# Moving scans, W1, an exponential, the marking of long rows and a LayerNorm operation of a sparse graph attention layer to other places

**Profiler page.** How to read it: one execution, slowest core, us unless ns; L and a number is a source line. 1 busy time by engine, 2 the same in 40 slices (tenths; PEclk the granted TensorE clock), 3 DMA queues, 4 the chain that set the end, 5 groups by cost and what they waited for, 6 DMA issues and landing times.

```text
span 302.5 us, 4737 instructions
## 1 busy us (share of the span) xinstructions
PE 252.8 (84%) x1508; PEld 217.6 (72%) x1508; DVE 223.5 (74%) x307; ACT 168.5 (56%) x486; POOL 153.4 (51%) x177
## 2 busy tenths in 40 slices
PE   8996999250899998988987699599999599998690
PEld 7442477140899997987976699589999499987480
DVE  0975914979078999999998998909899996975201
ACT  1133536921408788678679357956583647752531
POOL 6400047777726766766766467726778772000001
PEclk9999899756559999999999799959999989999897
DMA  6999668888971866856956435603382621000000
GB/s 212 366 401 404 217 212 252 266 252 263 319 259 24 274 165 207 276 148 230 289 150 224 119 79 159 165 30 98 116 302 80 180 75 31 20 1 17 20 21 16
DMA packets 31560, 52.45 MB, mean 173 GB/s; under 512 B 7017, under 2 KB 12909, under 8 KB 31419
## 3 DMA queue, kind: packets, MB, share of 16 engines
q1 hardware_dynamic: 18328, 27.54, 28.7%
q0 software_dynamic: 10480, 19.86, 21.2%
q10 hardware_dynamic: 2726, 4.73, 4.2%
HBM read 60.70 MB, written 6.42 MB: 222 GB/s over the span
## 4 chain that ended last, share of the span: by engine, by line
PE 37%; DVE 28%; issue 10%; DMA 9%; ACT 6%; SPq 5%; POOL 3%; POOLq 0%; DVEq 0%; ACTq 0%
PE psum L653 11%; PE psum L667 9%; DMA adj_ring<-in_adj_dram 8%; DVE idx L1114 7%; PE psum L635 6%; DVE prod L1185 4%; DVE pv L1241 4%; SPq L364 4%; DVE sc L1196 4%; PE psum L643 3%; PE psum L589 3%; POOL gath L475 2%; PE psum L612 2%; ACT adj_ring L979 2%; ACT hid L899 1%
## 5 line engine op out<-in xcount | busy, mean ns | idle before, releaser
L475 POOL DMA_INDIRECT gath<-kv_table,idx x112 | 114.6, 1023 | 71.9 <-issue 54.9
L653 PE MATMUL psum<-h_t,w 128*128 128x128 f32 x544 | 71.8, 287 | 4.9 <-ACT h_t L967 4.9
L653 PEld LDWEIGHTS psum<-h_t,w 128*128 128x128 f32 x544 | 69.3, 203 | 6.5 <-ACT h_t L967 5.5
L667 PE MATMUL psum<-w,hid 128*128 128x256 f32 x272 | 63.7, 387 | 3.5 <-ACT hid L899 3.5
L667 PEld LDWEIGHTS psum<-w,hid 128*128 128x128 f32 x272 | 51.4, 194 | 10.4 <-ACT hid L899 3.7
L635 PE MATMUL psum<-eye,pv 128*128 128x128 f32 x288 | 39.3, 297 | 15.8 <-DVE pv L1241 15.8
L635 PEld LDWEIGHTS psum<-eye,pv 128*128 128x128 f32 x288 | 36.1, 155 | 17.8 <-issue 11.0
L852 ACT ACTIVATE squares<-adj_ring,minus_half 128x2048 f16<-128x2048 int32 x16 | 31.9, 1995 | 23.6 <-DVE gath L1106 13.5
L899 ACT ACTIVATE hid<-psum,b_fold 128x128 f32<-128x128 f32 x136 | 38.8, 368 | 9.7 <-PE psum L653 9.3
L1196 DVE TENSOR_REDUCE sc<-prod 128x64 f32<-128x2048 f32 x17 | 38.9, 2286 | 0.6
L1241 DVE TENSOR_TENSOR pv<-gath,psum 128x2048 f32<-128x2048 f32 x16 | 36.6, 2287 | 1.6
(11 more groups left out here) (148 smaller groups left out, 287.4 us busy)
## 6 DMA issues: line engine op xcount, KB each, us to landing
adj_ring<-in_adj_dram SPq DMA_DIRECT2D x64, 256.0 KB, 7.0
kv_table<-gath ACTq DMA_DIRECT2D x16, 256.0 KB, 5.2
gath<-kv_table SPq DMA_DIRECT2D x13, 256.0 KB, 2.9
w<-in_w_dram SPq DMA_DIRECT2D x8, 256.0 KB, 5.5
out_dram<-outs SPq DMA_DIRECT2D x16, 128.0 KB, 2.9
gath<-kv_table,idx POOLq DMA_INDIRECT x112, 4.2
xt<-in_x_t_dram SPq DMA_DIRECT2D x3, 512.0 KB, 8.4
wkvq<-in_w_kvq_dram SPq DMA_DIRECT2D x3, 256.0 KB, 3.5
```

The costliest lines, as they stand in the source:

```text
L475: pool.indirect_dma_start(dst, None, table, bass.IndirectOffsetOnAxis(ap=ids, axis=0), bounds_check=N - 1, oob_is_err=False).then_inc(done ...
L653: last = mm(bank[FF1_BANK + f // HALF_FB][:, bass.ts(f % HALF_FB, P)], w1[:, k, bass.ts(f, P)], h1_t[:, k], start=f % HALF_FB == 0 and k = ...
L667: last = mm(dst, hid[:, f], w2[:, f], start=False, stop=f == FB - 1, skip_group_check=True)
```

**Timings so far.**

| what | before |
|---|---|
| median time | 304.07 us (303.89 to 304.31) |
| the profiled execution: time, span | 304.36 us, 302.5 us |
| TensorE (matmul) busy | 252.8 us, 84% |
| VectorE busy | 223.5 us, 74% |
| ScalarE busy | 168.5 us, 56% |
| GpSimd busy | 153.4 us, 51% |
| mean granted TensorE clock | 0.909 |
| third scan of the adjacency starts | 25.93 us |
| last K\|V copy starts | 37.88 us |
| first products of position 0 start | 52.45 us |
| products of position 2 start | 84.94 us |
| TensorE starts the sum over slots of position 8, 9, 11, 12, 14, 15 | 168.85, 181.46, 209.11, 219.41, 245.65, 257.06 us |

**Task.**

```python
mask = adj + eye(n)
q, k, v = (h @ Wq.T + bq), (h @ Wk.T + bk), (h @ Wv.T + bv)      # 8 heads of 32
scores = where(mask == 0, -1e9, q . k / sqrt(32))
ctx = softmax(scores) @ v
h1 = layer_norm(h + ctx @ Wo.T + bo, ln1_g, ln1_b)
ff = relu(h1 @ W1.T + b1) @ W2.T + b2
h2 = layer_norm(h1 + ff, ln2_g, ln2_b)
```

**Change tried.**

- K|V copies: three scans, not five, stand among them; scans 3 and 4 follow the copies, and their checks stand among the copies of Q. The biases are split into parts by GpSimd, not VectorE. The adjacency of tile 4 is loaded behind Wo.
- W1 is loaded before the adjacency of tile 6, and b2 is folded with it in position 0, ahead of the projection, not in position 1.
- LN2's second operation (times the root, plus the bias) is split for positions 0 to 8: ScalarE scales by the root, GpSimd adds the bias. `half` has two buffers.
- The long rows: VectorE makes the one-hot marks by one comparison in step 9; ScalarE made them by 16 squares and a relu in step 10. They are scanned in step 12, not 13, and their values are summed in two halves.
- ScalarE's exponential comes before the relus from step 9 on.

The core of the diff; declarations and the fallback for dense inputs are left out.

```diff
 WARM = 10
+POOL_OUTS = 8
...
-AHEAD = 8
+AHEAD = 9
+EARLY_SCANS = {3: 0, 7: 1, 11: 2}
...
             sp.dma_start(wkvq[:, :, 2 * D:3 * D], rows[:, :, 2 * D:3 * D]).then_inc(q_weights_in, 16)
-            for t in range(2, 5):
-                load_adj(t)
-            sp.dma_start(wo[:, :, 0:D], w_o.rearrange("(k p) n -> p k n", p=P)).then_inc(wo_in, 16)
             sp.dma_start(ln1_cols[:], ln1_columns).then_inc(wo_in, 16)
             sp.dma_start(bias_blocks[:], bias_row[:, 3 * D:5 * D].rearrange("o (a p) -> (o a) p", p=P)).then_inc(wo_in, 16)
+            load_adj(2)
+            load_adj(3)
+            sp.dma_start(wo[:, :, 0:D], w_o.rearrange("(k p) n -> p k n", p=P)).then_inc(wo_in, 16)
             sp.dma_start(b1[:], b_1).then_inc(w1_in[0], 16)
+            load_adj(4)
             for r in range(TABLE_PARTS):
                 sp.wait_ge(table_written[r], 16 * T // TABLE_PARTS)
             load_adj(5, paced=True)
-            load_adj(6, paced=True)
             for c in range(4):
                 if c >= 2:
                     sp.wait_ge(w1_in[c % 2], 16 * (c // 2 + 1 - c % 2))
                 sp.dma_start(w1[:, c // 2, bass.ts(c % 2, FF // 2)],
                              w_1.rearrange("(k p) n -> p k n", p=P)[:, c // 2, bass.ts(c % 2, FF // 2)]).then_inc(w1_in[c % 2], 16)
-            load_adj(7, paced=True)
+            load_adj(6, paced=True)
             for c in range(4):
...
+            load_adj(7, paced=True)
+            load_adj(8, paced=True)
...
+            pool.wait_ge(biases_in, 48)
+            g.tensor_copy(b_hi, b_raw).then_inc(bias_step, 1)
+            pool.wait_ge(bias_step, 1)
+            g.tensor_tensor(b_rest, b_raw, b_hi, ALU.subtract).then_inc(bias_step, 1)
+            pool.wait_ge(bias_step, 2)
+            g.tensor_copy(b_mid, b_rest).then_inc(bias_step, 1)
+            pool.wait_ge(bias_step, 3)
+            g.tensor_copy(bias_parts[0:32, :], b_hi[0:32]).then_inc(bias_step, 1)
+            g.tensor_copy(bias_parts[32:64, :], b_mid[32:64]).then_inc(bias_step, 1)
+            g.tensor_tensor(bias_parts[64:96, :], b_rest[64:96], b_mid[64:96], ALU.subtract).then_inc(bias_step, 1)
...
+            def ln2_shift(p):
+                r = p % OUT_RING
+                wait_alone(pool, out_scaled, p + 1)
+                g.tensor_tensor(outs[:, r], outs[:, r], ln2[:, 1], ALU.add).then_inc(out_ready, 1)
...
+                if 0 <= j - 3 <= POOL_OUTS:
+                    ln2_shift(j - 3)
+                if j == LONG - 5:
                     long_own()
+                elif j == LONG - 4:
+                    long_first(range(4))
                 elif j == LONG - 3:
-                    long_first(range(SLOTS))
+                    long_first(range(4, 8))
...
-                if t == T // 2:
+                if t == 4:
...
-                pe.wait_ge(weighed, p + 1)
                 parts = [p % 2] if tile_of(p) is not None else [0, 1]
-                for k in range(KD):
-                    for a in parts:
+                for a in parts:
+                    if tile_of(p) is None and a == 0:
+                        pe.wait_ge(long_half_weighed, 1)
+                    else:
+                        pe.wait_ge(weighed, p + 1)
+                    for k in range(KD):
...
-                if p == 1:
-                    pe.wait_ge(w1_in[0], 48)
-                    pe.wait_ge(w1_in[1], 32)
-                    fold_b2()
...
+                    pe.wait_ge(w1_in[0], 48)
+                    pe.wait_ge(w1_in[1], 32)
+                    fold_b2()
...
-                elif p == SCANNED_BY + 2:
+                elif p == SCANNED_BY + 1:
...
-                if t >= 3 and t % 2 == 1 and t < 13:
-                    check((t - 3) // 2)
+                if t in EARLY_SCANS:
+                    check(EARLY_SCANS[t])
...
                 q_copy(t)
+                if t in (3, 7):
+                    check(3 if t == 3 else 4)
...
+            def ln2_scale(p):
+                r = p % OUT_RING
+                act.wait_ge(half2, p + 1)
+                act.wait_ge(rstd_ready, p + 3)
+                if p >= OUT_RING:
+                    act.wait_ge(stored[r], 16 * stores_of(r, p))
+                af(outs[:, r], half[:, p % 2], ACT.Copy, scale=rstd[:, (p + 3) % 2, 1:2]).then_inc(out_scaled, 1)
...
-            def mark_places():
-                act.wait_ge(place_coded, 1)
-                act.wait_ge(checked, T)
-                for t in range(T):
-                    last = af(place_sq[:, t], col_no[:, 0:P], ACT.Square, bias=place_code[:, t:t + 1])
-                last.then_inc(place_squares, 1)
-                act.wait_ge(place_squares, 1)
-                af(onehot, place_sq, ACT.Relu, bias=ones[:, 0:1], scale=-1.0).then_inc(onehot_ready, 1)
...
+                if SCANNED_BY < j < LONG:
+                    exponent(j)
...
-                elif j == SCANNED_BY + 3:
+                elif j == SCANNED_BY + 2:
...
-                if j < LONG:
+                if j <= SCANNED_BY:
...
+                if 0 <= j - 3 <= POOL_OUTS:
+                    ln2_scale(j - 3)
...
-                if j == SCANNED_BY + 2:
-                    mark_places()
...
             h1_copy(LONG - 1)
+            exponent(LONG)
             spread_2(LONG - 2)
-            exponent(LONG)
...
-                if t >= 3 and t % 2 == 1 and t < 13:
-                    scan((t - 3) // 2)
+                if t in EARLY_SCANS:
+                    scan(EARLY_SCANS[t])
             dve.wait_ge(wo_in, 48)
             v.tensor_reduce(wo[:, :, D], wo[:, :, 0:D], AX.X, ALU.add).then_inc(wo_sums_ready, 1)
+            scan(3)
+            scan(4)
             dve.wait_ge(biases_turned, 1)
             v.tensor_copy(bias_cols[:], bank[FF2_BANK][:, 0:2 * KD]).then_inc(bias_cols_ready, 1)
             dve.wait_ge(bias_cols_ready, 1)
             v.tensor_tensor(h1_shift[:], ln1_cols[:, KD:2 * KD], b2_cols, ALU.add).then_inc(h1_shift_ready, 1)
-            for t in range(5, EARLY):
-                scan(t)
+            scan(5)
...
+                    if tile_of(p) is None and a == 0:
+                        last.then_inc(long_half_weighed, 1)
...
-                if p >= 1:
-                    dve.wait_ge(out_ready, p)
-                v.scalar_tensor_tensor(out=half[:], in0=bank[FF2_BANK + p % 2][:, 0:D], scalar=minus_mean[:, (p + 1) % 2, 1:2], in1=ln2[:, 0],
+                if 2 <= p <= POOL_OUTS + 2:
+                    dve.wait_ge(out_scaled, p - 1)
+                elif p >= 2:
+                    dve.wait_ge(out_ready, p - 1)
+                v.scalar_tensor_tensor(out=half[:, p % 2], in0=bank[FF2_BANK + p % 2][:, 0:D], scalar=minus_mean[:, (p + 1) % 2, 1:2], in1=ln2[:, 0],
...
-            def code_places():
+            def mark_places():
                 dve.wait_ge(places_copied, 1)
-                v.scalar_tensor_tensor(out=place_code[:], in0=places[:], scalar=float(N), in1=marks[:],
+                v.scalar_tensor_tensor(out=place_code[:], in0=places[:], scalar=float(N), in1=minus_marks[:],
                                        op0=ALU.subtract, op1=ALU.mult).then_inc(place_coded, 1)
+                dve.wait_ge(place_coded, 1)
+                dve.wait_ge(checked, T)
+                v.tensor_tensor(onehot, col_no[:, 0:P].unsqueeze(1).to_broadcast([P, T, P]),
+                                place_code[:].unsqueeze(2).to_broadcast([P, T, P]), ALU.is_equal).then_inc(onehot_ready, 1)
...
-                if j >= 3:
+                if j - 3 > POOL_OUTS:
+                    if j - 4 == POOL_OUTS:
+                        wait_alone(dve, out_ready, j - 3)
                     ln2_out(j - 3)
...
                 elif j == SCANNED_BY + 1:
-                    code_places()
-                elif j == LONG - 3:
+                    mark_places()
+                elif j == LONG - 4:
                     scan_long()
```

More of the change, by code:

```diff
@@ L120, in build @@
         hid = sb("hid", [P, FB, P])
-        half = sb("half", [P, D])
+        half = sb("half", [P, 2, D])
         outs = sb("outs", [P, OUT_RING, D])
@@ L140, in build @@
         marks = sb("marks", [P, T])
+        minus_marks = sb("minus_marks", [P, T])
         run = sb("run", [P, 2, 2 * T])
@@ L160, in build @@
         onehot = adj_ring[:, 1, 0:N // 2].bitcast(F16).rearrange("p (t n) -> p t n", t=T)
-        place_sq = adj_ring[:, 4, 0:N // 2].bitcast(BF16).rearrange("p (t n) -> p t n", t=T)
         long_gath = [adj_ring[:, 2 * a:2 * a + 2].rearrange("p r n -> p (r n)")[:, 0:SLOTS * 2 * D].bitcast(F32)
@@ L247, in build @@
         weighed = sem("weighed")
+        long_half_weighed = sem("long_half_weighed")
         ctx_summed = sem("ctx_summed")
@@ L281, in build @@
         half2 = sem("half2")
+        out_scaled = sem("out_scaled")
         out_ready = sem("out_ready")
@@ L289, in build @@
         place_coded = sem("place_coded")
-        place_squares = sem("place_squares")
         onehot_ready = sem("onehot_ready")
@@ L541, in _ @@
```

(27 more changed lines are left out.)

**Predicted.** VectorE was taken to set the pace up to about 169 us, TensorE and VectorE together behind that. Gains of 6 + 5 + 3 + 8 + 1 = 23 us gave 281 us, range 273 to 290.

**Outcome.** New time over old: 0.9635, so faster.

The changed kernel took 293.3 us (median of 4, 292.04 to 296.6), the kernel before 303.98 us beside it: a ratio of 0.9635, 95% interval 0.9594 to 0.9676. It is faster, by about 11 us where 23 us were forecast, and it lies above the range of 273 to 290 us.

The account below looks back on a forecast made before the run.

Parts of the forecast that it names:

- K|V copies sooner: Start: last K|V copy starts near 31 us, not 37.88; table, gathers and first products come about 6 us sooner.
- b2 folded in position 0: Position 0, before the projection: VectorE's 9.00 us wait for the folding goes, first root perhaps 2 us later; 5 us gained.
- LN2's second operation off VectorE: Steps 3 to 8: each second operation leaving VectorE saves 0.48 us, 6 times, 3 us; GpSimd can take the addition.
- The strongest way to a slower kernel: Addition makes GpSimd the bound of each step, delaying roots, relus and exponentials: 307 us; chance of slower 0.03.
- From step 9: From step 9: one comparison replacing 16 squares and a relu, earlier long-row scan and exponential ahead of relus bring 8 us.
- the scan of the long rows a step sooner: From step 9: counted as a gain within the 8 us there, with no size of its own.
- the exponential ahead of the relus: ScalarE from step 9: counted as a gain within the 8 us there, with no size of its own.
- The halves of the long rows: Long rows: summing their values half-wise brings 1 us.

Follow-up runs that it names:

- the changed kernel's second run: The changed kernel run once more with nothing edited: 293.62 us, ratio 0.9675 to the kernel before.

**Why the prediction was wrong.**

The direction was right and the size was not: 23 us were forecast, about 11 came. The kernel is faster mainly because the long rows are no longer marked by 16 squares and a relu on ScalarE: with the old marking, and with it the old places of picking and scanning, put back it took 298.67 us against 293.62 us, half of the gain. It is not as fast as forecast mainly because tiles 5 to 8 of the adjacency come late: with those tiles nearly empty of data it took 285.58 us, and with tiles 6 and 7 merely back in their old places among the loads, 289.09 us.

Term by term, in the profile of the changed kernel's second run:

- **K|V copies sooner, forecast 6 us, got 2.3 us (0.1 us in the first profile).** The copies ended 4.2 to 4.7 us sooner, at 33.2 to 33.7 instead of 37.88, not near 31: TensorE took 1.72 us for each tile's K|V and the last copies waited about 1 us for it each, so it was now the bound. The table was complete only 2.7 us sooner, at 37.88 instead of 40.60, since its last write took 3.46 us instead of 2.00. The first products then waited, as in the kernel before, for tile 5 of the adjacency, which may be asked for only once the table is written. I counted the gain of one producer as the gain of the stage, without asking when the last of the inputs would come.
- **b2 folded in position 0, forecast 5 us, got -0.6 us.** This is the step that failed most. The wait of 9.00 us for the folding did go, as forecast. But from the first products of position 0 to those of position 3 VectorE took 45.2 us, before 44.6. It waits 5.16 us for tile 6, 3.11 us for tile 7 and 2.53 us for the exponential of position 1, which now stands behind the folding. The prediction counted what an earlier W1 removes and put the loads that it passes at nothing. A queue that carries W1 sooner carries something else later, and the diff showed what: tile 6 behind W1, tile 7 behind W2. Moving tile 6 back alone was worth nothing (293.11 us), since tile 7 then held VectorE 8.16 us. Moving both back gave 4.5 us (2.9 to 4.2 by ratios) and left W1 in time. The rest, from 289.09 to 285.58 us, is what the volume of these tiles costs everything under way, in a stretch (38 to 78 us) in which the transfer engines are busy 0.73 to 0.88 of the time.
- **LN2's second operation off VectorE, forecast 3 us, got 2.6 us.** Six steps of 11.1 instead of 11.5 us make 2.2 of it. GpSimd takes 0.74 us for the addition, ScalarE 0.50 us for the scaling, and VectorE waited for neither. The strongest way to a slower kernel, GpSimd as the bound, did not come: it was 11.84 us busy of 15. No run took this term apart.
- **From step 9, forecast 8 us, got 4.5 us.** The marking, with the picking that hangs on it, brought more than half of the forecast by itself: positions 9 to 11 took 21.85 us instead of 27.66, and 27.41 with the old marking back. What failed is the rest of the sum, the scan of the long rows a step sooner and the exponential ahead of the relus, both counted as gains. Positions 11 to 14 took 36.54 us before and 38.47 us now, and 38.93 us with the scan in its old place and the exponential still ahead: a step sooner, the scan brought 0.5 us. The scan and its mask hold VectorE 5.85 us at the end of step 12; ScalarE, in its own order, waits 4.65 us for the next products before it may place the next Q, then 1.40 us for the scores that its exponential needs; the relus stand behind both, and TensorE stops 4.36 us and then runs its second layer in 6.45 us. In the kernel before it stopped 3.47 us there and took 5.41 us; these two differences are the 1.93 us. With the scan moved behind the next scores the stop went, but 2.6 of the 3.5 us came back one position later.
- **The exponential ahead of the relus.** With the long rows handled as in the kernel before and the exponential left ahead, positions 8 to 15 took 89.60 us, against 83.57 in the changed kernel and 88.04 in the kernel before. So the new handling of the long rows is worth 6.0 us there, and all else that changed behind position 8 costs 1.6 us. Of that, 2.4 us are lost from position 13 to 14 (18.33 us instead of 15.94), where ScalarE's exponential waits 1.40 us with the relus behind it. VectorE's wait for exponentials fell from 13.1 to 4.1 us in that run, and its wait for ScalarE's first guess of the root, which stands just ahead in VectorE's program and hangs on TensorE's projection, rose from 6.1 to 13.1 us. No run undid the exponential alone: that it costs rather than gains is read from these rows, not isolated.
- **The halves of the long rows, forecast 1 us:** the stretch from position 15 to the end is 1.3 us shorter. TensorE's wait of 1.28 us for the long rows' weighted values, ahead of their sum over slots, is gone, as the halves should bring it. No run took it apart.

**What to carry to other kernels.**

When a transfer is moved forward in a queue, list what it passes, and cost each of those by when its reader wants it; here moving one tile back only handed the wait to the next, and both had to go back. A wait that disappears is a gain only up to the next input that is due, so take the latest of all inputs, not the one that moved. And an operation that must sit somewhere in a full in-order program is not cheaper a step sooner, and one that waits for its input is not free at the head of a step: look at what stands behind it, there and on the engines that read it.

**What the runs showed of the hardware.**

The same folding of b2 (32 small matmuls) took 6.83 us in the changed kernel, where TensorE's granted clock was 0.50, its level of 1.2 GHz, from 70 to 77 us, and 3.89 us in the run with the old order of loads, where the clock was 0.84 on average from 67 to 72 us, so that most of it ran at 2.4 GHz. Both follow a stop of TensorE, of 12.94 and of 10.63 us, and the sum over slots between. The order of loads does not decide it: in two other runs with the changed order, behind stops of 14.46 and 12.68 us, it took 3.86 and 3.80 us. The Trainium skill, "TensorE: Matmul & The Clock Gate", part 1, says that the clock is at half rate by default and that activity releases it. The traces agree, and they show that the same work in the same place can fall on either side, 2.9 us apart.

The end of the kernel shows the same. The last first layer of the long rows, always behind stops of 2.07 and 0.90 us, took 5.47 us in four traces (the changed kernel twice, the run with nearly empty tiles, the run with tile 6 alone moved back) and 3.84 us in three (tiles 6 and 7 back in their old places, the scan of the long rows later, and the long rows handled as before). So two traces of this kernel can differ by 1.6 us at the end for no reason that lies in an edit.

A short stop costs more than itself: the wait of 4.36 us in front of the second layer was followed by a second layer of 6.45 us, a wait of 3.47 us by one of 5.41 us, where the same layer takes 3.62 us without a stop. The stops of 1.86 and 1.58 us in front of position 13, with the scan later, were followed by a sum over slots of 3.65 us instead of 1.91.
